# Perceiver block on 8 cores: cross-attention's value product in four column groups, with the output projection over both key halves

## The chip, the cores and the metric

The kernel runs on one Trainium2 chip, on all 8 of its cores, and the cores don't exchange anything. The metric is the device time of the slowest core, in microseconds. Each of the 8 cores works on one of the 4 batches, and two cores share a batch: they do nearly the same work and differ in the half of the columns of the last layer that they put out.

## What is computed

Six layers follow one another, each adding to `x` (4 batches of 128 rows of 512). The change lies in the fourth, a cross-attention with 16 heads of 32 from the 128 rows of `x` to 2048 rows of context:

```python
def _L1_xattn_ref(query, context, Wq, Wk, Wv, Wo):
    D_MODEL, N_HEADS = 512, 16
    D_HEAD = D_MODEL // N_HEADS
    Q = (query @ Wq.T).reshape(B, T_q, N_HEADS, D_HEAD)
    K = (context @ Wk.T).reshape(B, T_c, N_HEADS, D_HEAD)
    V = (context @ Wv.T).reshape(B, T_c, N_HEADS, D_HEAD)
    scores = jnp.einsum('bqhd,bkhd->bhqk', Q, K) / jnp.sqrt(D_HEAD)
    attn = jax.nn.softmax(scores, axis=-1)
    out = jnp.einsum('bhqk,bkhd->bqhd', attn, V).reshape(B, T_q, D)
    return out @ Wo.T

x = x + _L0_xattn_ref(ctx_1024, ctx_1024, _layernorm(x), mask, 32, ...)   # stage A
x = x + _L0_attn_ref(_layernorm(x), ...)                                  # stage B
x = x + _L0_ffn_ref(_layernorm(x), ...)                                   # stage C, 8 experts
x = x + _L1_xattn_ref(_layernorm(x), ctx_1024, ...)                       # stage D
x = x + _L1_attn_ref(_layernorm(x), ...)                                  # stage E
x = x + _L1_ffn_ref(_layernorm(x), ...)                                   # stage F, ternary weights
```

## The kernel before

It is one program with a hand-written instruction stream for each engine (SyncE, GpSimd, TensorE, ScalarE, VectorE) and semaphores between them. The order on each engine is the order in which its block is written, so nothing is scheduled by a tool. `bank(i)` is one of the eight 128x512 banks of PSUM, `ar(k, n)` and `tl(k, n)` are stretches of two large arenas in SBUF.

Stage D first projects keys and values from the context (`d_kt`, `d_v`) and the queries. Then it goes through the 16 heads, h = 0 to 15, with 4 pieces of 512 keys each:

- TensorE, `d_score(h, c)` (L824): one matmul for the scores of head h on piece c, into bank c. It waits until ScalarE has exponentiated the same piece of head h-1, since the bank is the same, and for c = 0 until the stacked keys of the head have landed.
- VectorE (L1722 to L1728): the maximum of each piece, then of the four, then the bias of the exponential (`d_nb`).
- ScalarE (L1244): four exponentials into `d_p`, with their row sums in `d_rs`.
- TensorE, `d_turn(h-1, c)` (L888): four transposes of exponentiated scores into one of banks 4, 5 and 7. ScalarE (L1002) or VectorE (L1715) copies each to `d_pt[h % 4]`, 16 blocks of 128 keys by 128 queries.
- TensorE, `d_mix_pair(q, part)` (L899), the value product of heads 2q and 2q+1: 16 matmuls, 8 key blocks times the two heads, each with 32 columns of `d_v` as weights. Head h writes the 32 partitions of column group h % 4 of bank 6, so a burst alternates between two groups. There are two bursts for each pair (`part`), one burst after the fourth score of each head from h = 3 on.
- `keep_clock(.., 2)` (L620) is two matmuls that nobody reads, ahead of the scores of each head.

Before a head's scores its keys are stacked: high part, low part, high part, 32 partitions each, by three DMAs from SBUF to SBUF on SyncE's queue (L530), into one of `NST` = 4 buffers `d_ks`. Head h waits for the low part of its group of four heads (`d_kld`) and for the scores of head h-4. Behind the stack of head 3 in the same queue stands the load of the output projection's weights `d_wo` (L533), behind that of head 15 the weights of stage E (L536 to L545) and of stage F (L549).

At the end of the stage VectorE sums `d_rs`, takes the reciprocals and spreads them over 32 columns for each head (`d_rx`, L1739 to L1741), TensorE transposes that (L920), VectorE copies it out of PSUM (L1744) and multiplies bank 6 by it (L1746). Four matmuls (`gemm`, L624) project the result with `d_wo`, and VectorE adds it to `x` (L1349).

Of the kernel before, what the change touches and what calls it, by code (L numbers as in the profile page):

```python
# [50 lines left out]
def build(nc, a, out, stages=LAST):  # L51
    ctx = ExitStack()
    with ctx:
# [36 lines left out]
        def ar(kb, n):  # L90
            return AR[:, kb * KB:(kb + n) * KB]
# [106 lines left out]
        d_wo = v3(ar(0, 8), KC)  # L198
# [174 lines left out]
        d_stacked = [sem(f"d_k_stacked{i}") for i in range(NST)]  # L373
        d_pj = sem("d_pj")
# [26 lines left out]
        fw_landed = [sem(f"f_w{i}_landed") for i in range(2)]  # L401
        fb_landed = sem("f_b_landed")
# [27 lines left out]
        def _(sp):  # L430
# [82 lines left out]
            if stages >= 4:  # L513
# [7 lines left out]
                for h in range(H0):  # L521
# [10 lines left out]
                    if h == 3:  # L532
                        sp.dma_start(d_wo, a["l1x_w"][3]).then_inc(w_landed[3], 16)  # L533
# [12 lines left out]
            if stages >= 6:  # L546

                for i in range(2):
                    sp.dma_start(f_wb[i], wq[:, wq_part[i]]).then_inc(fw_landed[i], 16)  # L549
                    if i == 0:  # L550
                        sp.dma_start(f_b1, a["l1f_b1"].partition_broadcast(P)).then_inc(fb_landed, 16)
                        sp.dma_start(f_b2, a["l1f_b2"].partition_broadcast(P)).then_inc(fb_landed, 16)
# [47 lines left out]
        def _(pe):  # L600
# [206 lines left out]
            if stages >= 4:  # L807
# [84 lines left out]
                def d_mix_pair(q, part):  # L892
# [26 lines left out]
                for g in range(KC):  # L919
                    last = pe.transpose(bank(1)[:, P * g:P * (g + 1)], d_rx[:, P * g:P * (g + 1)], ident[:, :])  # L920
                last.then_inc(d_rt, 1)
# [49 lines left out]
            if stages >= 6:  # L971
# [7 lines left out]
                pe.wait_ge(fw_landed[0], 16)  # L979
# [318 lines left out]
        def _(v):  # L1298
# [336 lines left out]
            if stages >= 4:  # L1635
# [82 lines left out]
                for h in range(H0):  # L1718
# [16 lines left out]
                    if h + 2 < NPC:  # L1735
                        d_low_keys(h + 2)
# [188 lines left out]
```

## Time and profile before

| what | value |
|---|---|
| median of 3 runs | 659.73 us (646.3 to 663.57) |
| the profiled execution | 650.13 us, span of its slowest core 647.9 us |
| spans of the 8 cores | 638.9 to 647.9 us |
| TensorE busy | 600.2 us, 93% of the span |
| VectorE, ScalarE busy | 456.5 us (70%), 373.6 us (58%) |
| granted clock, mean by core | 0.971 to 0.981 |

The span is the time from a core's first to its last instruction, and the profiled execution's own time is 2.2 us longer than it. The trace is of core 0, the slowest. A float32 matmul shows as two records in the trace, so a burst of the value product, 16 matmuls, is 32 records. The heads of stage D run from about 487 to 579 us of the span.

### The profile page before, as it was taken

What the parts mean: (1) busy time and instruction counts of PE and PEld (TensorE: products, weight loads), DVE (VectorE), ACT (ScalarE), POOL (GpSimd) and SP (SyncE); (2) the same over time, 40 slices, a digit from 0 to 9 for tenths busy, and PEclk for the clock granted to TensorE, in tenths of its full rate; (3) what the DMA queues carried; (4) which work ended last, traced back from release to release, by engine and by line L of the source; (5) the groups of instructions that cost most, each with busy time, mean ns of one, the idle gap of its engine ahead of it and who ended that gap; (6) DMA issues with size and microseconds to landing.
All of it is one profiled execution on the core that took longest, in us unless ns stands there. A gap on an engine that the chain in (4) does not pass through costs nothing.

```text
span 647.9 us, 9475 instructions; the slowest of 8 cores (638.9 to 647.9 us)
## 1 busy us (share of the span) xinstructions
PE 600.2 (93%) x3678; PEld 487.5 (75%) x3678; DVE 456.5 (70%) x658; ACT 373.6 (58%) x582; POOL 18.9 (3%) x50
## 2 busy tenths in 40 slices
PE   8997997998799999999999969999997899999987
PEld 7796976776554677888877768999965788869756
DVE  6557877667557869999988955227969588734845
ACT  3557775545238368777767735742238698833506
POOL 1000000000000000000000000111300000000000
PEclk9988999897999989999999989999999899999999
DMA  7976899767900599999999976753867886749600
GB/s 202 320 255 202 264 289 328 214 206 224 340 16 1 164 323 296 330 329 341 325 335 334 330 269 200 256 194 107 257 190 169 190 183 138 217 177 297 218 1 8
DMA packets 25594, 146.39 MB, mean 226 GB/s; under 512 B 4048, under 2 KB 4304, under 8 KB 11984
## 3 DMA queue, kind: packets, MB, share of 16 engines
q1 hardware_dynamic: 21712, 127.98, 64.5%
q0 software_dynamic: 3840, 17.83, 8.6%
q8 instruction: 29, 0.48, 0.3%
q14 instruction: 13, 0.11, 0.1%
HBM read 129.94 MB, written 3.28 MB: 206 GB/s over the span
## 4 chain that ended last, share of the span: by engine, by line
PE 52%; DMA 18%; DVE 17%; ACT 8%; issue 3%; SPq 1%; POOL 0%; ACTq 0%; DVEq 0%; POOLq 0%
DMA AR<-in_moe_w 10%; PE PS L632 8%; PE PS L633 7%; PE PS L634 7%; PE PS L624 7%; PE PS L899 4%; PE PS L888 4%; DMA AR<-in_ctx_n 3%; PE PS L705 3%; PE PS L620 2%; DMA AR<-in_w1t_f 2%; ACT RR L1002 2%; DMA AR<-in_w2t_f 2%; PE PS L824 2%; DVE RR L1546 1%
## 5 line engine op out<-in xcount | busy, mean ns | idle before, releaser
L632 PE MATMUL PS<-RR 128*128 128x256 f32 (+1 forms) x464 | 159.1, 343 | 8.2 <-DVE RR L1605 4.1
L633 PE MATMUL PS<-RR 128*128 128x256 f32 (+1 forms) x464 | 156.1, 336 | 0.0
L634 PE MATMUL PS<-RR 128*128 128x256 f32 (+1 forms) x464 | 155.8, 336 | 0.0
L632 PEld LDWEIGHTS PS<-RR 128*128 128x128 f32 x464 | 90.3, 195 | 22.2 <-issue 7.6
L1002 ACT ACTIVATE RR<-AR 128x1024 fp32r<-128x1024 f32 (+2 forms) x73 | 84.5, 1183 | 31.8 <-PE PS L634 17.7
L634 PEld LDWEIGHTS PS<-RR 128*128 128x128 f32 x464 | 90.3, 195 | 8.6
L633 PEld LDWEIGHTS PS<-RR 128*128 128x128 f32 x464 | 90.4, 195 | 7.9 <-issue 0.2
L1002 ACT ACTIVATE ARR<-AR 128x1024 fp32r<-128x1024 f32 (+1 forms) x54 | 60.9, 1146 | 13.1 <-PE PS L699 7.2
L1244 ACT ACTIVATE AR<-PS,d_nbias 128x512 f32<-128x512 f32 x64 | 43.1, 689 | 10.0 <-DVE d_nbias L1728 10.0
L1722 DVE TENSOR_REDUCE d_mx<-PS 128x1 f32<-128x512 f32 x64 | 41.5, 687 | 4.9 <-PE PS L824 4.9
L620 PE MATMUL PS<-ident 128*128 128x128 f32 x304 | 40.4, 288 | 2.6 <-POOL identb L574 2.4
L620 PEld LDWEIGHTS PS<-ident 128*128 128x128 f32 x304 | 38.7, 204 | 5.1 <-POOL identb L574 2.3
L1385 DVE TENSOR_TENSOR RR<-AR,RR 128x1024 fp32r<-128x1024 f32 x32 | 38.3, 1219 | 5.2 <-ACT RR L1002 5.1
L888 PE MATMUL PS<-ident,AR 128*128 128x128 f32 x256 | 40.0, 281 | 1.3 <-ACT AR L1002 0.7
L1002 ACT ACTIVATE AR<-PS 128x512 f32<-128x512 f32 (+1 forms) x46 | 26.1, 602 | 24.2 <-PE PS L634 19.0
L1551 DVE TENSOR_TENSOR ARR<-AR,ARR 128x1024 fp32r<-128x1024 f32 x32 | 38.9, 1216 | 0.5 <-ACT ARR L1002 0.5
L888 PEld LDWEIGHTS PS<-ident,AR 128*128 128x128 f32 x256 | 31.3, 143 | 8.5 <-issue 3.4
L824 PE MATMUL PS<-RR 96*128 96x512 f32 x64 | 31.1, 494 | 5.7 <-ACT AR L1244 3.0
L624 PE MATMUL PS<-AR,TL 128*128 128x512 f32 x72 | 31.3, 593 | 1.1 <-ACT TL L1002 1.1
L1546 DVE TENSOR_TENSOR RR<-AR,RR 128x2048 fp32r<-128x2048 f32 x14 | 32.0, 2284 | 0.0
L1009 ACT ACTIVATE root<-rstd 128x1 f32<-128x1 f32 (+1 forms) x9 | 1.8, 203 | 49.3 <-DVE rstd L1332 29.5
L1002 ACT ACTIVATE TL<-PS 128x512 f32<-128x512 f32 (+2 forms) x30 | 16.5, 574 | 21.2 <-PE PS L606 8.2
(245 smaller groups left out, 1058.0 us busy)
## 6 DMA issues: line engine op xcount, KB each, us to landing
AR<-in_ctx_t SPq DMA_DIRECT2D x20, 1024.0 KB, 8.7
AR<-in_moe_w SPq DMA_DIRECT2D x20, 1024.0 KB, 15.0
AR<-in_moe_w SPq DMA_DIRECT2D x32, 512.0 KB, 15.3
TL<-in_moe_w SPq DMA_DIRECT2D x12, 1024.0 KB, 14.1
AR<-in_ctx_n SPq DMA_DIRECT2D x11, 1024.0 KB, 10.2
RR<-AR SPq DMA_DIRECT2D x32, 256.0 KB, 5.1
AR<-in_l1a_w SPq DMA_DIRECT2D x3, 2048.0 KB, 10.3
TL<-in_ctx_n SPq DMA_DIRECT2D x5, 1024.0 KB, 9.3
```

The lines of the kernel that those rows point to most:

```text
L620: pe.matmul(bank(i)[:, 0:P], ident[:, :], ident[:, :], start=True, stop=True)
L624: last = pe.matmul(dst, lhs(i), rhs(i), start=(i == 0), stop=(i == k - 1))
L632: pe.matmul(dst, lh(i), rh(i), start=(i == 0), stop=False)
L633: pe.matmul(dst, lh(i), rl(i), start=False, stop=False)
L634: last = pe.matmul(dst, ll(i), rh(i), start=False, stop=(i == k - 1))
L824: pe.matmul(bank(c), d_qs[0:STACK, 4 * (h % 4) + h // 4, :], d_ks[h % NST][0:STACK, CH * c:CH * (c + 1)], start=True, stop=True).then_inc( ...
L888: last = pe.transpose(bank(TB[n % len(TB)])[:, P * j:P * (j + 1)], d_p[h % 2][:, CH * g + P * j:CH * g + P * (j + 1)], ident[:, :])
L1002: return act.activation(dst, src, ACT.Copy)
L1244: act.activation(d_p[h % 2][:, CH * c:CH * (c + 1)], bank(c), ACT.Exp, bias=d_nbias[:, h % 2:h % 2 + 1], scale=float(DH0) ** -0.5, accum_o ...
L1546: v.tensor_tensor(c_wl[u % NWS], c_w12[u % N12], c_wh[u % NWS].bitcast(F32), ALU.subtract) \
L1551: v.tensor_tensor(c_3l[u % 2], c_w3[u % N3], c_3h[u % 2].bitcast(F32), ALU.subtract).then_inc(c_3ld, 1)
L1722: v.tensor_reduce(mx[:, c:c + 1], bank(c), AX, ALU.max).then_inc(d_mxd, 1)
```

## The change

The value product of a burst is laid out over all four column groups: group i takes head 2q + i // 2 and of its keys the half i % 2, key blocks k or k + 8. Each pair of heads therefore gives two partial sums of 32 rows for each head, in two column groups, and four pairs fill bank 6. VectorE copies the bank out when heads 0 to 7 are done (at head 10, into `d_o0`), and heads 8 to 15 fill it again. The reciprocals are made for eight heads at a time (`d_invert`, at head 12 and at the end) and spread over 64 columns for each head. The output projection adds the two partial sums by contracting over both, with each weight row twice: `d_wo` is now two tiles, loaded by 16 DMAs of 32 partitions instead of one DMA, and the projection has 8 matmuls instead of 4. These loads stand behind the stack of head 15 and wait until every stack has landed. The loads of stage F now wait for `x_added`, since one of the new tiles lies where they write; some semaphores are shared.

```diff
-        d_wo = v3(ar(0, 8), KC)
+        d_wo = [v3(ar(0, 8), KC), v3(ar(96, 8), KC)]
+        d_o0 = X[:, 0, :]
+        d_rx0 = XO.rearrange("p a n -> p (a n)")
...
-                    if h == 3:
-                        sp.dma_start(d_wo, a["l1x_w"][3]).then_inc(w_landed[3], 16)
+                for i in range(NST):
+                    sp.wait_ge(d_stacked[i], 16 * 3 * H0 // NST)
+                for i in range(4):
+                    for odd in range(2):
+                        rows = slice(64 * odd + 32 * (i // 2), 64 * odd + 32 * (i // 2) + 32)
+                        for half in range(2):
+                            sp.dma_start(d_wo[half][32 * i:32 * i + 32, odd:KC:2, :],
+                                         a["l1x_w"][3][rows, 2 * half:2 * half + 2, :]) \
+                                .then_inc(w_landed[3] if i + odd + half == 0 else d_stacked[3], 16)
...
+                sp.wait_ge(x_added, X_D)
                 for i in range(2):
-                    sp.dma_start(f_wb[i], wq[:, wq_part[i]]).then_inc(fw_landed[i], 16)
+                    sp.dma_start(f_wb[i], wq[:, wq_part[i]]).then_inc(d_stacked[i], 16)
...
-                    for k in range(8 * part, 8 * part + 8):
-                        for h in (2 * q, 2 * q + 1):
-                            i = h % 4
-                            last = pe.matmul(bank(6)[32 * i:32 * i + 32, P * (h // 4):P * (h // 4 + 1)],
-                                             d_v[:, k, DH0 * h:DH0 * (h + 1)], d_pt[i][:, k, :],
-                                             start=(k == 0), stop=(k == 15))
+                    if (q, part) == (KC, 0):
+                        pe.wait_ge(d_o, 1)
+                    for k in range(4 * part, 4 * part + 4):
+                        for i in range(4):
+                            h, n = 2 * q + i // 2, k + 8 * (i % 2)
+                            last = pe.matmul(bank(6)[32 * i:32 * i + 32, P * (q % KC):P * (q % KC + 1)],
+                                             d_v[:, n, DH0 * h:DH0 * (h + 1)], d_pt[h % 4][:, n, :],
+                                             start=(k == 0), stop=(k == 7))
...
-                for c in range(NCH):
-                    d_turn(H0 - 1, c)
+                d_turn(H0 - 1, 0)
+                d_turn(H0 - 1, 1)
+                pe.wait_ge(d_rxd, 1)
+                d_turn_sums(d_rx0, 1)
+                d_turn(H0 - 1, 2)
+                d_turn(H0 - 1, 3)
                 d_mix_pair(H0 // 2 - 2, 1)
-                pe.wait_ge(d_rxd, 1)
...
+                pe.wait_ge(d_rxd, 2)
+                d_turn_sums(d_rx, 2)
                 d_mix_pair(H0 // 2 - 1, 0)
                 d_mix_pair(H0 // 2 - 1, 1)
-                pe.wait_ge(d_o, 1)
                 pe.wait_ge(w_landed[3], W_D)
-                gemm(bank(0), lambda i: d_xo[:, i, :], lambda i: d_wo[:, i, :], KC).then_inc(proj_done, 1)
+                pe.wait_ge(d_stacked[3], F_W + 16 * 15)
+                for half, xo in enumerate((v3(d_o0, KC), d_xo)):
+                    pe.wait_ge(d_o, 2 + half)
+                    for i in range(KC):
+                        last = pe.matmul(bank(0), xo[:, i, :], d_wo[half][:, i, :], start=(half == 0 and i == 0),
+                                         stop=(half == 1 and i == KC - 1))
+                last.then_inc(proj_done, 1)
...
+                    if h == 10:
+                        v.wait_ge(d_mix, KC)
+                        v.tensor_copy(d_o0, bank(6)).then_inc(d_o, 1)
+                    if h == 12:
+                        d_invert(0, d_rx0)
                 d_take(H0 - 1)
                 v.wait_ge(d_exp, 4 * H0)
-                link(v.tensor_reduce(d_ri[:, 0:H0], d_rs[:, :, :], AX, ALU.add))
...
+                d_invert(1, d_rx)
                 v.wait_ge(d_rt, 1)
-                link(v.tensor_copy(d_rx, bank(1)))
+                v.wait_ge(d_o, 1)
+                v.tensor_tensor(d_o0, d_o0, bank(1), ALU.mult).then_inc(d_o, 1)
+                v.wait_ge(d_rt, 2)
+                link(v.tensor_copy(d_rx, bank(2)))
                 v.wait_ge(d_mix, H0 // 2)
                 v.tensor_tensor(d_xo, v3(bank(6), KC), v3(d_rx, KC), ALU.mult).then_inc(d_o, 1)
```

The order of the instructions moves at three places. The first is SyncE's queue between the stacks of heads 3 and 4 (`RR<-TL` and `RR<-AR` are stacks, `in_l1x_w` here the projection's weights). Before:

```order
L530 DMA RR<-TL 32x2048 [waits d_pj,d_kl_done]
L530 DMA RR<-TL 32x2048 x2
L533 DMA AR<-in_l1x_w 128x2048
L530 DMA RR<-AR 32x2048 [waits d_s,d_kl_done]
L530 DMA RR<-AR 32x2048 x2
```

In the changed kernel, at the same place:

```order
L531 DMA RR<-TL 32x2048 [waits d_pj,d_kl_done]
L531 DMA RR<-TL 32x2048 x2
L531 DMA RR<-AR 32x2048 [waits d_s,d_kl_done]
L531 DMA RR<-AR 32x2048 x2
L531 DMA RR<-AR 32x2048 [waits d_s,d_kl_done]
```

The load between the two stacks is gone. The second place is the same queue behind the stack of head 15 (`in_l1a_w` are weights of stage E, `ternary_weights` of stage F). Before:

```order
L530 DMA RR<-AR 32x2048 x2
L536 DMA AR<-in_l1a_w 128x4096
L540 DMA AR<-in_l1a_w 128x4096 [waits q_stored2,d_s,q_stored1,q_stored0]
L542 DMA TL<-in_l1a_bv 128x1024 [waits d_mix]
L543 DMA TL<-in_l1a_bo 128x512
L544 DMA AR<-in_l1a_w 128x4096
L545 DMA AR<-in_l1a_wo 128x4096
L549 DMA AR<-ternary_weights 128x8192
```

In the changed kernel:

```order
L531 DMA RR<-AR 32x2048 x2
L539 DMA AR<-in_l1x_w 32x2x512 [waits d_k_stacked2,d_k_stacked3,d_k_stacked1,d_k_stacked0]
L539 DMA AR<-in_l1x_w 32x2x512 x15
L544 DMA AR<-in_l1a_w 128x4096
L548 DMA AR<-in_l1a_w 128x4096 [waits q_stored2,d_s,q_stored1,q_stored0]
L550 DMA TL<-in_l1a_bv 128x1024 [waits d_mix]
L551 DMA TL<-in_l1a_bo 128x512
L552 DMA AR<-in_l1a_w 128x4096
L553 DMA AR<-in_l1a_wo 128x4096
L558 DMA AR<-ternary_weights 128x8192 [waits x_added]
```

Sixteen small loads now stand ahead of all weights of stage E. The third place is TensorE's stream at the end of the stage (L888 are the transposes of head 15, L899 bursts of the value product, L920 the transposed reciprocals, L624 the projection). Before:

```order
L888 MATMUL PS<-ident,AR 128x128 [waits d_pte,d_exp]
L888 MATMUL PS<-ident,AR 128x128 x3
L899 MATMUL PS<-AR 32x128 [waits d_pto,d_pte]
L899 MATMUL PS<-AR 32x128 x15
L920 MATMUL PS<-ident,Y 128x128 [waits d_rx_done]
L920 MATMUL PS<-ident,Y 128x128 x3
L899 MATMUL PS<-TL,AR 32x128 [waits d_pto,d_pte]
L899 MATMUL PS<-TL,AR 32x128 x15
L899 MATMUL PS<-TL,AR 32x128 [waits d_pto,d_pte]
L899 MATMUL PS<-TL,AR 32x128 x15
L624 MATMUL PS<-AR,Y 128x512 [waits w3_landed,d_o]
L624 MATMUL PS<-AR,Y 128x512 x3
```

In the changed kernel (L910 is the value product, L928 the transposed reciprocals, L947 the projection):

```order
L910 MATMUL PS<-AR 32x128 [waits d_pto,d_pte]
L910 MATMUL PS<-AR 32x128 x15
L928 MATMUL PS<-ident,Y 128x128 [waits d_rx_done]
L928 MATMUL PS<-ident,Y 128x128 x3
L910 MATMUL PS<-TL,AR 32x128 [waits d_pto,d_pte]
L910 MATMUL PS<-TL,AR 32x128 x15
L910 MATMUL PS<-TL,AR 32x128 [waits d_pto,d_pte]
L910 MATMUL PS<-TL,AR 32x128 x15
L947 MATMUL PS<-AR,X 128x512 [waits d_o,d_k_stacked3,w3_landed]
L947 MATMUL PS<-AR,X 128x512 x3
L947 MATMUL PS<-AR,Y 128x512 [waits d_o]
L947 MATMUL PS<-AR,Y 128x512 x3
```

The projection has a second half, which alone waits for the last multiplication, and its first half waits for 16 loads instead of one. Four transposes of the first eight heads' reciprocals stand further up, among the transposes of head 15.

## Rows read from the trace of the kernel before

**Rows 1.** The page's first part: busy time and share of the span.

```profile
PE 600.2 (93%) x3678; PEld 487.5 (75%) x3678; DVE 456.5 (70%) x658; ACT 373.6 (58%) x582; POOL 18.9 (3%) x50
```

**Rows 2.** Busy us of PE, PEld, DVE, ACT, POOL in ten us of heads.

```profile
530.00:540.00 10.00, 10.00 (x111) 8.73 (x110) 8.28 (x17) 8.82 (x24) 0.00 (x0) 1.00 0.55 117
```

**Rows 3.** Timeline of PE, one head in the steady part: start, duration, instructions.

```profile
544.22 0.48 PE L824 MATMUL PS<-RR 96*128 96x512 f32 x1
...
546.65 1.94 PE L899 MATMUL PS<-AR 128*32 128x128 f32 x32
548.52 0.66 PE L888 MATMUL PS<-ident,AR 128*128 128x128 f32 x4
549.02 0.61 PE L620 MATMUL PS<-ident 128*128 128x128 f32 x4
549.38 0.48 PE L824 MATMUL PS<-RR 96*128 96x512 f32 x1
```

**Rows 4.** Timeline of ACT: first exponential of heads 2, 3, 4 and 15.

```profile
497.48 0.73 ACT L1244 ACTIVATE AR<-PS,d_nbias 128x512 f32<-128x512 f32 x1
...
502.08 0.69 ACT L1244 ACTIVATE AR<-PS,d_nbias 128x512 f32<-128x512 f32 x1 [0.22 <-DVE d_nbias L1728]
...
511.70 0.69 ACT L1244 ACTIVATE AR<-PS,d_nbias 128x512 f32<-128x512 f32 x1 [0.22 <-DVE d_nbias L1728]
...
568.53 0.69 ACT L1244 ACTIVATE AR<-PS,d_nbias 128x512 f32<-128x512 f32 x1 [0.74 <-DVE d_nbias L1728]
```

**Rows 5.** Timeline of PE in head 3: first and last score, first burst.

```profile
498.44 0.47 PE L824 MATMUL PS<-RR 96*128 96x512 f32 x1 [0.57 <-ACT AR L1244]
...
500.46 0.47 PE L824 MATMUL PS<-RR 96*128 96x512 f32 x1
...
500.87 1.94 PE L899 MATMUL PS<-AR 128*32 128x128 f32 x32
```

**Rows 6.** One burst's timeline, cut off at 541.61 and at 541.70.

```profile
541.49 0.30 PE L899 MATMUL PS<-TL,AR 128*32 128x128 f32 x2
541.49 0.41 PE L899 MATMUL PS<-TL,AR 128*32 128x128 f32 x4
```

**Rows 7.** Lines by form: full-width float32 matmuls of 128 columns.

```profile
L624 PE MATMUL PS<-XO,AR 128*128 128x128 f32 x160 | 18.3, 276 | 0.8 <-DVE XO L1345 0.8
```

**Rows 8.** Head 4's stack: SP's timeline, the chain, and the waits.

```profile
492.70 1.23 SPq L533 DMA_DIRECT2D AR<-in_l1x_w  x1
494.65 0.60 SPq L530 DMA_DIRECT2D RR<-AR  x1
...
498.12 8.33 DMA RR<-AR
...
PE PS L824 <- DMA RR<-AR: 2.7, 1, 2.7
```

**Rows 9.** SP's last stacks; issue durations, landing of L530; landing of L540.

```profile
553.70 1.24 SPq L536 DMA_DIRECT2D AR<-in_l1a_w  x1
...
L530 SPq DMA_DIRECT2D RR<-AR x32: 507/1214/2786, 494.6 to 552.4; - x32
DMA to landing us min/median/max: 2.9/5.0/10.9
...
DMA to landing us min/median/max: 7.7/7.7/7.7
```

**Rows 10.** End of the stage: timeline of PE and DVE.

```profile
574.97 3.69 PE L899 MATMUL PS<-TL,AR 128*32 128x128 f32 x64
579.52 3.70 PE L624 MATMUL PS<-AR,Y 128*128 128x512 f32 x8 [0.86 <-DVE Y L1746]
...
573.75 0.43 DVE L1741 COPY Y<-d_ri 128x512 f32<-128x512 f32 x1
578.77 0.69 DVE L1746 TENSOR_TENSOR Y<-PS,Y 128x512 f32<-128x512 f32 x1 [3.00 <-PE PS L899]
583.25 0.69 DVE L1349 TENSOR_TENSOR X<-X,PS 128x512 f32<-128x512 f32 x1 [3.79 <-PE PS L624]
```

More of the change, by code:

```diff
@@ L373, in build @@
         d_stacked = [sem(f"d_k_stacked{i}") for i in range(NST)]
+        F_W = 16 * 3 * H0 // NST
         d_pj = sem("d_pj")
@@ L399, in build @@
         e_zev = sem("e_zev")
-        fw_landed = [sem(f"f_w{i}_landed") for i in range(2)]
-        fb_landed = sem("f_b_landed")
         q_abs = sem("q_abs")
@@ L546, in _ @@
             if stages >= 6:
+                sp.wait_ge(x_added, X_D)
                 for i in range(2):
-                    sp.dma_start(f_wb[i], wq[:, wq_part[i]]).then_inc(fw_landed[i], 16)
+                    sp.dma_start(f_wb[i], wq[:, wq_part[i]]).then_inc(d_stacked[i], 16)
                     if i == 0:
-                        sp.dma_start(f_b1, a["l1f_b1"].partition_broadcast(P)).then_inc(fb_landed, 16)
-                        sp.dma_start(f_b2, a["l1f_b2"].partition_broadcast(P)).then_inc(fb_landed, 16)
+                        sp.dma_start(f_b1, a["l1f_b1"].partition_broadcast(P)).then_inc(d_stacked[2], 16)
+                        sp.dma_start(f_b2, a["l1f_b2"].partition_broadcast(P)).then_inc(d_stacked[2], 16)
             sp.wait_ge(x_added, (X_A, X_B, X_B, X_D, X_E, X_F)[stages - 1])
@@ L914, in _, with d_turn_sums @@
                         d_turn(h - 1, c)
-                for c in range(NCH):
-                    d_turn(H0 - 1, c)
+                def d_turn_sums(rx, b):
+                    for g in range(KC):
+                        last = pe.transpose(bank(b)[:, P * g:P * (g + 1)], rx[:, P * g:P * (g + 1)], ident[:, :])
+                    last.then_inc(d_rt, 1)
+                d_turn(H0 - 1, 0)
[4 more added lines that the diff above has]
+                d_turn(H0 - 1, 3)
                 d_mix_pair(H0 // 2 - 2, 1)
-                pe.wait_ge(d_rxd, 1)
-                for g in range(KC):
-                    last = pe.transpose(bank(1)[:, P * g:P * (g + 1)], d_rx[:, P * g:P * (g + 1)], ident[:, :])
-                last.then_inc(d_rt, 1)
+                pe.wait_ge(d_rxd, 2)
+                d_turn_sums(d_rx, 2)
                 d_mix_pair(H0 // 2 - 1, 0)
                 d_mix_pair(H0 // 2 - 1, 1)
-                pe.wait_ge(d_o, 1)
                 pe.wait_ge(w_landed[3], W_D)
-                gemm(bank(0), lambda i: d_xo[:, i, :], lambda i: d_wo[:, i, :], KC).then_inc(proj_done, 1)
+                pe.wait_ge(d_stacked[3], F_W + 16 * 15)
[5 more added lines that the diff above has]
+                last.then_inc(proj_done, 1)
             if stages >= 5:
@@ L978, in _ @@
                 pe.wait_ge(f_ytd, 1)
-                pe.wait_ge(fw_landed[0], 16)
+                pe.wait_ge(d_stacked[0], F_W + 16)
                 for f in range(4):
@@ L990, in _ @@
                     last.then_inc(f_t, 1)
-                pe.wait_ge(fw_landed[1], 16)
+                pe.wait_ge(d_stacked[1], F_W + 16)
                 for i in range(FC):
@@ L1716, in d_take, with d_invert @@
                                 .then_inc(d_pto, 1)
+                def d_invert(half, rx):
+                    heads = slice(8 * half, 8 * half + 8)
+                    if half == 0:
+                        v.wait_ge(d_exp, 4 * 8)
+                    link(v.tensor_reduce(d_ri[:, heads], d_rs[:, heads, :], AX, ALU.add))
+                    inverse = d_ri[:, H0 + 8 * half:H0 + 8 * half + 8]
+                    link(v.reciprocal(inverse, d_ri[:, heads]))
+                    v.tensor_copy(rx.rearrange("p (h d) -> p h d", h=8),
+                                  inverse.unsqueeze(2).broadcast_to([P, 8, 2 * DH0])).then_inc(d_rxd, 1)
                 for h in range(H0):
@@ L1817, in _ @@
                 v.tensor_scalar(f_yb, y_own, MAGIC, None, ALU.subtract).then_inc(f_ybd, 1)
-                v.wait_ge(fb_landed, 32)
+                v.wait_ge(d_stacked[2], F_W + 32)
                 link(v.tensor_scalar(f_x, x_own[:, 0:DH], side[:, 0:1], None, ALU.mult))
```

3 lines of the change are left out of this document (removed).

## The prediction

> **What bounds the kernel now.** I read the busy shares first: TensorE is busy for 93% of the span, the next engine for 70% [rows 1]. So a shorter stream on TensorE pays wherever TensorE really ends last, and the stage decides. In the heads of stage D TensorE is busy for 10.00 of ten microseconds, ScalarE for 8.82 and VectorE for 8.28 [rows 2]: TensorE is the bound there, but two others stand close behind it.
>
> The timeline of one head shows the loop: from the first score at 544.22 to the next head's at 549.38 are 5.16 us, and 1.87 of them pass between the start of the value product's burst (546.65) and the transposes behind it (548.52) [rows 3]. Over heads 4 to 15 ScalarE's first exponentials say the same: (568.53 - 511.70) / 11 = 5.17 us for each head [rows 4].
>
> Two earlier heads show what the loop takes when TensorE has no burst in it. Head 3's first exponential starts 502.08 - 497.48 = 4.60 us after head 2's [rows 4]. This is a ring through three engines: exponential, score into the freed bank (498.44, so 0.96 after the exponential), last score (500.46), maximum and bias, next exponential (502.08) [rows 4, 5]. It is the floor behind TensorE.
>
> Between heads 3 and 4 stand 511.70 - 502.08 = 9.62 us [rows 4], the largest hole of the stage. The waits name it: the scores of head 4 wait 2.7 us for their stacked keys, and on the chain a stacking DMA stands for 8.33 us, from 498.12 to 506.45 [rows 8]. In its queue the output projection's weights (L533, issued at 492.70) stand just ahead of that stack (494.65) [rows 8].
>
> **The burst.** A full-width float32 matmul of 128 columns takes two records of 18.3 / 160 = 0.114 us each [rows 7]. A burst has 32 records, so one after another it would take 3.65 us; it takes 1.87. Cut off at 541.61 its timeline has two records, at 541.70 four [rows 6]: they go in pairs, a new pair each 0.109 us or so (1.87 less the first fill of 0.13, over 16 pairs), one record in each of the two column groups. The change keeps 16 matmuls and 32 records and spreads them over four groups. If four records go where two went, there are 8 steps instead of 16: 8 x 0.109 + 0.13 = 1.00 us, 0.87 less. The other end of the bound is no overlap beyond two, 1.87 us as now. Nothing in this trace runs four groups at once. I take 1.00, because both groups run at the full pace of one, so what they share doesn't bind yet.
>
> Here a rule speaks against the change. The first two records of a burst already appear together, ahead of any pair that could have formed behind them [rows 6]. With the two records of one float32 matmul standing next to each other in one column group, this asks that the first record of the second matmul passes the second record of the first. The Trainium skill ("TensorE: Matmul & The Clock Gate", Part 3: Packing small matmuls) says that matmuls are "strict FIFO, no reordering" in start and end. By that rule four groups would overlap only at the border between one matmul and the next, just as two do, and the burst would stay at 1.87; by the row it is 1.00. I go by the row and keep the rule as a rival.
>
> **The heads.** From burst to next score TensorE now needs 549.38 - 546.65 = 2.73 us [rows 3]; less 0.87 it is 1.86. The floor's ring asks for that score 0.96 after the exponential of 502.08, at 503.04, and the burst there starts at 500.87: 2.17 us [rows 4, 5]. So TensorE drops out as the bound with 0.31 us to spare (any burst under 1.31 us will do), and the period falls to 4.60, not to 5.16 - 0.87 = 4.29. ScalarE's 8.82 of ten are 4.55 us for a head, VectorE's 8.28 are 4.27 [rows 2], both under 4.60 but ScalarE barely. Heads 5 to 15 gain 11 x (5.17 - 4.60) = 6.3 us. VectorE gets a copy of bank 6 (0.69, like the copies beside it) at head 10, where it has no low keys to make any more, and at head 12 a spread of 0.43 [rows 10] with two smaller instructions ahead of it; a tenth or two of the latter may show. Take 6.1.
>
> **The hole at head 4.** Without the weights ahead of it the stack of head 4 has only the stack of head 3 to follow. A stacking DMA lands 5.0 us after issue at the median [rows 9]. Issued from 494.65 and with some 0.6 us for each of the three, the last lands at about 501, and the loop asks for it at 503.04. So the period falls from 9.62 to 4.60: 5.0 us. The worst landing of 10.9 us [rows 9] would put it at 507, as now, and save nothing; that one is in this crowd itself, so I take the whole 5.0.
>
> **The end of the stage.** Before: the sixth pair's second burst, transposed reciprocals, two bursts from 574.97 to 578.66, the multiplication on VectorE, and the projection from 579.52 to 583.25 [rows 10]. Now the transposes wait for the spread reciprocals, which VectorE has at 573.75 + 0.43 = 574.18 [rows 10] whatever TensorE does; so the burst ahead of them gives nothing, and the transposes end near 574.8 instead of 575.0. The two last bursts take 1.87 together instead of 3.69 and end at about 576.7, 2.0 earlier. Then the projection: eight matmuls, twice 3.70 [rows 10], 7.0 with the ends overlapped, of which the first four need only the product that VectorE made long before. The last multiplication (0.69, with its waits 0.86) [rows 10] is hidden under them. So it ends at 583.7 against 583.25 now: 0.5 us later. The sums of the first eight heads are four transposes, 0.66 us at most by rows of their kind [rows 3], among the transposes of head 15, where TensorE waits for ScalarE's copies anyway.
>
> **The moved loads.** In the trace the queue is through with its stacks at 553.70 [rows 9]. At that point the heads have gained 5.0 + 5 x 0.57 = 7.8, so it becomes 545.9, and the wait for the last landing adds some 3.8: 549.7. Then 16 DMAs of 128 KB. A stack DMA costs the queue 0.51 us at least and 1.21 at the median, when bytes back up (256 KB each) [rows 9]; with half the bytes 0.6 is the nearest value. 549.7 + 9.6 + 2.9 for the shortest landing [rows 9] = 562.2. They are asked for at 576.7 less the 11.1 gained above, 565.6: in time, by 3.4 us. At 1.21 each they would come at 572.0 and cost 6.4. Behind them the first two weight tiles of stage E move 2 MB each in 7.7 us [rows 9], to about 567 and 575. The projection ends at 583.7 - 11.1 = 572.6, and a layer norm and the use of the first tile come before the second is asked for, so neither is late. The loads of stage F wait longer, but they are used a whole stage later.
>
> **The sum.** Heads 6.1, hole 5.0, end of the stage -0.5: 10.6 us off 650.13, the profiled execution, gives 639.5. The runs shown are 646.3, 659.73 and 663.57; with the profiled one the four have a median of 654.9. The sum off that is 644.3. I predict 644 for a median of runs like these. A measurement of this kernel tells about 2% from no change, and this is 1.6%.
>
> **Rivals.**
>
> Four groups are no faster than two, by strict order or because something they share is full. For it: no row shows four. Against it: the pairs of rows 6. Then the heads stay at 5.16, the hole still closes (5.0), and the projection's second half costs 2.6 without shorter bursts to pay for it: -2.4, so 652.5. Chance 0.15.
>
> The small loads come late by 3 to 7 us, because 64 pieces of 2 KB each cost the queue more than 0.8 us. For it: the median of 1.21. Against it: those are backed-up stacks of twice the bytes. Then 10.6 - 5 = 5.6 remain: 649. Chance 0.18.
>
> Slower than before: the same loads, with a price at which all is lost. 16 DMAs decide: 549.7 + 16c + 2.9 has to pass 565.6 + 10.6, so c has to be over 1.48 us. The dearest issue among the stacks took 2.79 [rows 9]; with that the projection would start 31 us late, and the time would be 675. Half of that, 660, is the likelier size. Chance 0.05.
>
> ScalarE, at 4.55 us in each head, becomes the bound of heads 5 to 9 with its high keys, and some tenths are lost in each: 646. Chance 0.12, little different from the forecast.
>
> The forecast itself has 0.5.
>
> **How the numbers follow.** The range takes the forecast on either kind of execution (639.5 less the error of a floor that could be a little lower, to 644.3) and reaches to the first rival's 652.5: 633 to 655. Faster by over 2% needs 13 us, which asks for heads under the floor or for a luckier set of runs: 0.25. Slower by over 2% is the third rival at its full size: 0.05. Within 2%: 0.7.
>
> **What the changed kernel's profile would show.** The first exponentials 4.6 us apart from head 3 on, with no 9.62 among them and no wait of the scores for a stack. Bursts of 1.0 us with four records in each step. Idle time on TensorE ahead of the scores, ended by ScalarE's exponential. The projection's eight matmuls without a wait for the loads of L539, the last of which is issued near 559. If the bursts are still 1.87, the first rival is right; if the projection waits for a DMA, the second or third.

## The result, and the profile after

The changed kernel takes 643.04 us (median of 4 runs, 634.87 to 652.77); the kernel before, over four runs in all, 653.01 (644.88 to 663.57). Their ratio is 0.985, with a 95% interval of 0.9805 to 0.9895; runs in which the cores of one die were granted a lower clock (two of the changed kernel's four, 650.08 and 652.77 us, against 634.87 and 635.99) are left out of the ratio but not of the medians, so no run took the 643.04 itself. A second comparison, on another chip, gave 639.01 against 649.79: 0.9822 (0.9794 to 0.985). The forecast was 644, within 2%.

The profiled execution is one of 635.99 us, and its trace is of core 4, the slowest. The page's first part, to be laid beside [rows 1]:

```profile
PE 586.5 (93%) x3689; PEld 474.0 (75%) x3690; DVE 456.8 (72%) x663; ACT 372.7 (59%) x582; POOL 19.0 (3%) x50
```

TensorE is busy for 13.7 us less. The span fell by 14.0 us, from 647.9 to 633.9. Not all of that is the change's: head 0's first exponential already comes 3.75 us earlier (483.69 against 487.44), after code that is the same in both kernels, on another core of another execution. So I measure the stage itself, from head 3's first exponential to VectorE's addition of the projection. Before it took 583.25 - 502.08 = 81.17 us [rows 4, 10]. The same two instructions after, from ScalarE's and VectorE's timelines (columns: start, duration, instruction, idle time before it and what ended it), with the exponentials of heads 4, 5 and 15 between:

```profile
498.33 0.69 ACT L1267 ACTIVATE AR<-PS,d_nbias 128x512 f32<-128x512 f32 x1 [0.22 <-DVE d_nbias L1762]
...
502.95 0.73 ACT L1267 ACTIVATE AR<-PS,d_nbias 128x512 f32<-128x512 f32 x1
...
507.55 0.69 ACT L1267 ACTIVATE AR<-PS,d_nbias 128x512 f32<-128x512 f32 x1 [0.22 <-DVE d_nbias L1762]
...
553.54 0.69 ACT L1267 ACTIVATE AR<-PS,d_nbias 128x512 f32<-128x512 f32 x1 [0.74 <-DVE d_nbias L1762]
...
568.81 0.69 DVE L1372 TENSOR_TENSOR X<-X,PS 128x512 f32<-128x512 f32 x1 [6.27 <-PE PS L947]
```

568.81 - 498.33 = 70.48 us, so 10.7 less. Head 4 comes 4.62 us after head 3 where it took 9.62 [rows 4], and heads 5 to 15 take (553.54 - 502.95) / 11 = 4.60 us each where they took 5.17.

TensorE's timeline of one head answers to [rows 3]; the last line is the same burst cut off at 497.24:

```profile
496.71 0.47 PE L833 MATMUL PS<-RR 96*128 96x512 f32 x1
497.12 1.08 PE L910 MATMUL PS<-AR 128*32 128x128 f32 x32
498.13 0.66 PE L897 MATMUL PS<-ident,AR 128*128 128x128 f32 x4
498.62 0.61 PE L629 MATMUL PS<-ident 128*128 128x128 f32 x4
499.25 0.47 PE L833 MATMUL PS<-RR 96*128 96x512 f32 x1
...
497.12 0.32 PE L910 MATMUL PS<-AR 128*32 128x128 f32 x4
```

The burst still has 32 records but gives way after 498.13 - 497.12 = 1.01 us, and four of them stand side by side at once where two did [rows 6]. Behind the last L629 TensorE now has a short rest before the score.

Where the margin went shows in ten microseconds of heads (busy us of PE, PEld, DVE, ACT, POOL), beside [rows 2], and in the waits from 498 to 553 us:

```profile
505.00:515.00 10.00, 9.85 (x120) 8.15 (x119) 9.38 (x20) 9.78 (x28) 0.00 (x0) 1.00 0.63 133
```

```profile
ACT AR L1267 <- DVE d_nbias L1762: 3.5, 9, 1.0
...
PE PS L833 <- ACT AR L1267: 0.2, 1, 0.2
```

Three engines are now nearly full: TensorE 9.85, ScalarE 9.78 and VectorE 9.38 of ten. No score waits for a stack any more, and the granted clock of the stretch (the 1.00 in its row) is the upper of TensorE's two levels.

The moved loads, from SyncE's queue (duration of issue: min/median/max, first and last start), and the end of the stage, from the timelines of TensorE and VectorE, which answer to [rows 9] and [rows 10]:

```profile
L539 SPq DMA_DIRECT2D AR<-in_l1x_w x16: 312/427/1796, 544.7 to 553.3; - x16
...
DMA to landing us min/median/max: 2.5/3.7/4.7
```

```profile
557.52 1.08 PE L910 MATMUL PS<-AR 128*32 128x128 f32 x32
559.16 0.66 PE L928 MATMUL PS<-ident,Y 128*128 128x128 f32 x4 [0.56 <-DVE Y L1749]
559.75 1.95 PE L910 MATMUL PS<-TL,AR 128*32 128x128 f32 x64
561.63 3.70 PE L947 MATMUL PS<-AR,X 128*128 128x512 f32 x8
565.17 3.60 PE L947 MATMUL PS<-AR,Y 128*128 128x512 f32 x8
...
558.68 0.43 DVE L1749 COPY Y<-d_ri 128x512 f32<-128x512 f32 x1
...
561.84 0.69 DVE L1785 TENSOR_TENSOR Y<-PS,Y 128x512 f32<-128x512 f32 x1 [1.29 <-PE PS L910]
```

The last load is issued at 553.3 and lands by 558.0 even at the slowest 4.7; the projection starts at 561.63 without a wait. The transposes of the sums wait for the spread reciprocals, the last two bursts run through, the last multiplication (561.84) lies under the projection's first half, and the projection itself takes twice as long as before.

### The profile page after: what moved, and what is told of

Its sections match the earlier page's. It is cut to its first block, busy times and chain, and to the rows that moved or that the text cites. A ratio compares the mean times of both kernels' runs of the same rounds, so it can differ in the third digit from the quotient of the medians.

```text
span 633.9 us, 9521 instructions; the slowest of 8 cores (625.3 to 633.9 us)
## 1 busy us (share of the span) xinstructions
PE 586.5 (93%) x3689; PEld 474.0 (75%) x3690; DVE 456.8 (72%) x663; ACT 372.7 (59%) x582; POOL 19.0 (3%) x50
## 4 chain that ended last, share of the span: by engine, by line
PE 58%; DVE 18%; DMA 12%; ACT 8%; issue 3%; ACTq 0%; DVEq 0%
PE PS L641 9%; PE PS L643 9%; PE PS L642 9%; PE PS L633 6%; DMA AR<-in_moe_w 5%; PE PS L897 4%; PE PS L714 2%; DMA AR<-in_w1t_f 2%; PE PS L833 2%; DMA AR<-in_w2t_f 2%; PE PS L910 2%; DMA AR<-in_ctx_n 2%; ACT RR L1025 2%; PE PS L706 1%; DVE RR L1569 1%
## 5 line engine op out<-in xcount | busy, mean ns | idle before, releaser
L629 PE MATMUL PS<-ident 128*128 128x128 f32 x304 | 39.5, 284 | 2.6 <-POOL identb L583 2.4
L629 PEld LDWEIGHTS PS<-ident 128*128 128x128 f32 x304 | 37.8, 200 | 5.2 <-POOL identb L583 2.4
L633 PE MATMUL PS<-AR,TL 128*128 128x512 f32 x72 | 31.3, 593 | 1.1 <-ACT TL L1025 1.1
L798 PE MATMUL PS<-ARR,XR 128*128 128x512 f32 x64 | 27.6, 432 | 0.9 <-DVE ARR L1574 0.9
```

The lines of the kernel that those rows point to most:

```text
L629: pe.matmul(bank(i)[:, 0:P], ident[:, :], ident[:, :], start=True, stop=True)
L633: last = pe.matmul(dst, lhs(i), rhs(i), start=(i == 0), stop=(i == k - 1))
```

## The experiments

Two of the three chips granted TensorE a lower clock in the rest of the program: mean 0.89 to 0.91 on all cores in the first batch (experiments 1 to 4), and on cores 0 to 3 in the second (5 to 8), where I read core 4. So the whole times are some 680 us there for the kernel before (679.81 and 683.42). The theories are judged by the heads and by the stage, and whole times are compared within a batch alone. The heads agree between cores to a few hundredths of a microsecond wherever no score waits for a stack. At the stage's end the granted clock was 0.81 on some cores (in experiment 3 on core 4, from 601.5 to 603.4), and their stretch is up to 0.9 us longer than that of the others. "The stage" is the stretch measured above: 81.2 before on core 0, 70.5 after on core 4. Over the cores it was 78.3 to 83.6 before, and 70.5 after on every one.

**1. The load alone** (in the kernel before).

```diff
-                    if h == 3:
-                        sp.dma_start(d_wo, a["l1x_w"][3]).then_inc(w_landed[3], 16)
+                sp.dma_start(d_wo, a["l1x_w"][3]).then_inc(w_landed[3], 16)
...
+                sp.wait_ge(w_landed[3], W_D)
                 sp.wait_ge(d_mix, H0 // 2)
```

> The kernel before with one edit: the single load of the projection's weights stands behind the stack of head 15 instead of head 3; groups and projection as before. Theory (the hole at head 4 is made by this load): the first exponential of head 4 comes 4.6 us after head 3's on every core, where it came 6.8 to 11.2 us after; the later heads stay at 5.17, the time from head 3's first exponential to the end of the projection falls from 81.2 us (78.3 to 83.6 by core) to 76.2, and the total by 4 to 6 us. Rival (the stacks themselves fill the DMA queues): the hole stays over 8 us and so does the total.

ScalarE's first exponentials of heads 3, 4 and 5 on core 0 (5.46 and 5.16 us apart, and within 0.01 the same on every core):

```profile
526.53 0.69 ACT L1244 ACTIVATE AR<-PS,d_nbias 128x512 f32<-128x512 f32 x1 [0.22 <-DVE d_nbias L1728]
...
531.99 0.69 ACT L1244 ACTIVATE AR<-PS,d_nbias 128x512 f32<-128x512 f32 x1 [0.51 <-DVE d_nbias L1728]
...
537.15 0.69 ACT L1244 ACTIVATE AR<-PS,d_nbias 128x512 f32<-128x512 f32 x1 [0.51 <-DVE d_nbias L1728]
```

The stage takes 76.64 us on all eight cores, where before it took 78.3 to 83.6, by core. So the load's place alone is worth 4.5 us on core 0 and 1.7 to 6.9 over the cores; the rest of the change is worth 6.2. In time: 674.14 against 679.81, ratio 0.9929 (0.9905 to 0.9952). Head 4 doesn't fall to the 4.60 that I gave it but to 5.46. Its first score comes 1.52 us after head 3's exponential, where the ring has 0.96: with the old bursts TensorE is late there too, by the 0.56 us that a burst of 1.87 is over the 1.31 that fits. Head 5, at 5.45 before, is then 5.16.

**2. The load back at its old place** (in the changed kernel).

```diff
+                    if h == 3:
+                        sp.dma_start(d_wo[0], a["l1x_w"][3]).then_inc(w_landed[3], 16)
                 for i in range(NST):
                     sp.wait_ge(d_stacked[i], 16 * 3 * H0 // NST)
+                sp.wait_ge(w_landed[3], W_D)
...
-                pe.wait_ge(w_landed[3], W_D)
+                pe.wait_ge(w_landed[3], W_D + 16)
...
-                pe.wait_ge(w_landed[3], W_E)
+                pe.wait_ge(w_landed[3], W_E + 16)
```

> The changed kernel with the 1 MB load put back between the stacks of heads 3 and 4; it is written over by the sixteen loads later, so the result doesn't change. Theory: the hole of head 4 comes back, 6.8 to 11.2 us between the first exponentials of heads 3 and 4 by core, all others stay at 4.60, and the total rises by 4 to 6 us. Rival (the faster heads or the emptier queue had closed the hole): 4.6 us as in the changed kernel.

On core 1: SyncE's queue, a piece of the chain, the first score of head 4, and busy times and granted clock (0.50) while head 4's scores run.

```profile
516.89 1.23 SPq L534 DMA_DIRECT2D AR<-in_l1x_w  x1
518.77 7.54 SPq L531 DMA_DIRECT2D RR<-AR  x7
...
521.25 10.62 DMA RR<-AR
...
531.90 0.79 PE L836 MATMUL PS<-RR 96*128 96x512 f32 x1 [4.80 <-DMA RR<-AR]
...
531.90:536.00 4.10, 4.09 (x16) 3.55 (x16) 2.08 (x3) 1.20 (x2) 0.00 (x0) 0.50 1.01 232
```

The hole is back on every core, at 8.0 to 11.5 us for head 4 (core 1: 11.48). The later heads keep 4.60, but for head 5, which takes 4.8 to 5.3 on three cores. The ratio is 0.9932 (0.9906 to 0.9958). Experiments 1 and 2 show from both sides that one load of 1 MB ahead of the three stacks of one head makes the hole, 3.4 to 6.9 us of it over the 4.60.

Not all of that is waiting for the keys. The same place in the kernel before, on core 0:

```profile
506.50 0.80 PE L824 MATMUL PS<-RR 96*128 96x512 f32 x1 [2.66 <-DMA RR<-AR]
...
506.50:509.50 3.00, 3.00 (x11) 2.61 (x12) 1.38 (x2) 0.63 (x2) 0.00 (x0) 0.50 0.97 221
```

TensorE idles for 2.66 us, and when the keys have landed its granted clock is 0.50, the lower of its two levels (1.2 GHz instead of 2.4). The first score comes at 506.50 instead of 503.04 [rows 4, 5], 3.46 us late. From it to head 4's first exponential are 5.20 us where head 3 has 3.64 [rows 4, 5]: 1.56 more, at half the clock. The two make the 5.0. The fall came on seven of the eight cores of the kernel before and on all eight here, after idle times of 1.80 to 4.80 us; core 4 of the kernel before, which idled for 1.41, kept the full clock and has the shortest hole (6.82). Here the keys are 1.7 to 4.7 us late, and the clock adds 0.9 to 2.1.

**3 and 4. The order of the burst's matmuls.** The same sixteen matmuls in the same four groups: first groups 0 and 1, then 2 and 3; or one group after another.

```diff
-                    for k in range(4 * part, 4 * part + 4):
-                        for i in range(4):
+                    for k, i in [(k, i) for two in ((0, 1), (2, 3)) for k in range(4 * part, 4 * part + 4) for i in two]:
+                        if True:
```

```diff
-                    for k in range(4 * part, 4 * part + 4):
-                        for i in range(4):
+                    for i in range(4):
+                        for k in range(4 * part, 4 * part + 4):
```

> The changed kernel with the same 16 matmuls of each burst in another order: groups 0 and 1 alternate for eight matmuls, then groups 2 and 3. Theory (a burst's time is the number of steps, a step holds one record of each group that has one next in line): 16 steps, 1.87 us, and TensorE bounds the heads at 5.16 us again. Rival (TensorE looks past 16 records of two groups and starts the other two): the burst stays near 1.0 us and the heads at 4.60.

> The changed kernel with each burst in the order of the groups: all four matmuls of group 0, then of 1, 2 and 3. If nothing is passed (strict order), 32 steps less the three borders, 3.3 to 3.6 us, and heads of 6.7 us. If TensorE looks a whole group of 8 records ahead, two groups overlap and the burst takes about 1.9 us; if it looks past all 24, it takes 1.0 us. I expect a number in between, 2 to 3 us.

The pairs' timeline of TensorE, one burst whole, and then cut off at 543.20 and 543.30 (the count at the end of each row is what had started):

```profile
542.77 1.54 PE L910 MATMUL PS<-TL,AR 128*32 128x128 f32 x32
542.77 0.63 PE L910 MATMUL PS<-TL,AR 128*32 128x128 f32 x8
542.77 0.78 PE L910 MATMUL PS<-TL,AR 128*32 128x128 f32 x12
```

The same with one group after another, whole, cut off at 540.58 and at 540.64:

```profile
540.12 2.46 PE L910 MATMUL PS<-TL,AR 128*32 128x128 f32 x32
540.12 0.62 PE L910 MATMUL PS<-TL,AR 128*32 128x128 f32 x4
540.12 0.76 PE L910 MATMUL PS<-TL,AR 128*32 128x128 f32 x6
```

Both bursts come out between the theories. The pairs take 1.54 us by the timeline, where the changed kernel's has 1.08 and the one before 1.94; group by group it is 2.46. The record starts tell why. With pairs, the first four steps of 0.109 us start two records each, and then four start at once (x8, x12): the first records of groups 2 and 3, while groups 0 and 1 still have three records each to start. For four steps all four groups run, then the last two alone: 12 steps instead of 16 or 8. Group by group, four records go alone, and with the fifth the first of group 1 starts, again with three of group 0 still to come. So TensorE started a record of another column group ahead of three waiting records of each group before it (six in all with the pairs), and not ahead of four. The trace doesn't name a record's group; that is read from the counts. The first four records of group 0 start one by one, which also shows that the two records of one float32 matmul don't go side by side. Whether TensorE looks past the waiting records, or hands all records out in order to a short queue for each group, these runs can't tell. The loop follows the burst: 4.79 and 5.65 us for a head, 73.5 (on cores at the full clock) and 86.5 us for the stage.

**5 and 6. How much room TensorE has.** One idle matmul more in each head, and two.

```diff
-                        keep_clock(TB[n % len(TB)], 2)
+                        keep_clock(TB[n % len(TB)], 3)
```

> The changed kernel with three idle matmuls ahead of each head's scores instead of two, 0.22 us more on TensorE in each head. Theory (TensorE is not the bound of the heads any more and has 0.2 to 0.3 us to spare): heads stay at 4.60 us, at most 4.65. Rival (TensorE is still the bound): 4.82.

> The changed kernel with four idle matmuls, 0.44 us more in each head. Theory: beyond the spare time, so TensorE binds again and heads take 4.60 + 0.44 - 0.25 = 4.79 us. Rival (TensorE bound all along): 5.04. Rival (spare time of more than 0.44): 4.60.

Each idle matmul costs TensorE 0.22 us, two records that start 0.11 apart. With one more (x6 records, and the score that follows) the heads stay at 4.60 and the stage at 70.46; from TensorE's timeline:

```profile
518.03 0.83 PE L629 MATMUL PS<-ident 128*128 128x128 f32 x6
518.66 0.47 PE L833 MATMUL PS<-RR 96*128 96x512 f32 x1
```

With two more the heads take 4.75 and the stage 72.31. ScalarE's first exponentials of two heads, on core 4:

```profile
511.20 0.69 ACT L1267 ACTIVATE AR<-PS,d_nbias 128x512 f32<-128x512 f32 x1 [0.22 <-DVE d_nbias L1762]
...
515.95 0.69 ACT L1267 ACTIVATE AR<-PS,d_nbias 128x512 f32<-128x512 f32 x1
```

Of 0.44 us added 0.15 show, so TensorE had 0.29 to spare.

**7. What a load costs the queue.** The same 2 MB in 64 loads of 32 KB instead of 16 of 128 KB.

```diff
-                            sp.dma_start(d_wo[half][32 * i:32 * i + 32, odd:KC:2, :],
-                                         a["l1x_w"][3][rows, 2 * half:2 * half + 2, :]) \
...
+                            for r in range(2):
+                                for s in (0, 16):
...
+                                    sp.dma_start(d_wo[half][32 * i + s:32 * i + s + 16, odd + 2 * r, :],
+                                                 a["l1x_w"][3][row:row + 16, 2 * half + r, :]) \
...
-                pe.wait_ge(d_stacked[3], F_W + 16 * 15)
+                pe.wait_ge(d_stacked[3], F_W + 16 * 63)
```

> The changed kernel with the same 2 MB of projection weights in 64 loads of 32 KB instead of 16 of 128 KB, behind the same wait. Theory (the queue pays for each load, 0.43 us, not for its bytes): 27.5 us of issuing, the last one lands about 13 us after the last burst, and the projection waits that long: its end comes 13 us later, the total 649. Rival (the queue pays for bytes): no wait, the total unchanged.

SyncE's queue and TensorE's timeline on core 4:

```profile
L541 SPq DMA_DIRECT2D AR<-in_l1x_w x64: 310/420/1443, 542.2 to 573.5; - x64
...
DMA to landing us min/median/max: 1.7/1.8/2.9
```

```profile
575.41 5.43 PE L949 MATMUL PS<-AR,X 128*128 128x512 f32 x8 [16.22 <-issue]
```

A quarter of the bytes costs nearly the same issue: 0.42 us against 0.43 at the median. From first to last the loads are 31.3 / 63 = 0.50 us apart, against (553.3 - 544.7) / 15 = 0.57 with 128 KB. The last of them is issued at 573.5, lands 1.8 us later, and the projection starts at 575.41 after 16.22 us of idling. The stage takes 88.5 us, 18.0 more, where I had expected 13. The late start is 16.3 of the 18.0, more than 13 because the loads are spaced wider than their issue alone. The other 1.7 are the clock again: behind the idling the granted clock is 0.51 from 575.4 to 579.0, and the projection's first half takes 5.43 us where it took 3.70. Loads that come late are the mechanism of the second and the third rival.

**8. A shorter ring.** The scale goes into the matrix that makes the queries, so that VectorE gets the bias from the four maxima in one instruction instead of two.

```diff
-                                       bias=d_nbias[:, h % 2:h % 2 + 1], scale=float(DH0) ** -0.5,
+                                       bias=d_nbias[:, h % 2:h % 2 + 1], scale=1.0,
...
-                            v.tensor_copy(d_pick[:, :, DH0 * r:DH0 * (r + 1)], v3(ident[:, :], 4))
+                            v.tensor_scalar(d_pick[:, :, DH0 * r:DH0 * (r + 1)], v3(ident[:, :], 4), float(DH0) ** -0.5, None, ALU.mult)
...
-                    v.tensor_reduce(mx[:, 4:5], mx[:, 0:4], AX, ALU.max).then_inc(d_mxd, 1)
...
-                    v.tensor_scalar(d_nbias[:, h % 2:h % 2 + 1], mx[:, 4:5], -float(DH0) ** -0.5, None,
-                                    ALU.mult).then_inc(d_nb, 1)
+                    v.tensor_reduce(d_nbias[:, h % 2:h % 2 + 1], mx[:, 0:4], AX, ALU.max, negate=True).then_inc(d_nb, 1)
```

> The changed kernel with the bias of the exponential in one instruction of VectorE instead of two: the scale goes into the matrix that picks the queries, and the maximum over the four pieces is taken with its sign turned. Theory (the ring exponential, score, maximum, bias binds the heads): 0.19 us less in each head, 4.41, where ScalarE can follow; heads 4 to 9, where it copies keys as well and is busy for 4.55, gain less; 1.3 to 2.5 us in all. Rival (an engine's own work binds): heads stay at 4.60.

The stage takes 69.16 us on core 4, 1.3 less. The heads now alternate, 4.61 and 4.41, up to head 9, and take 4.37 after that. ScalarE's and VectorE's timelines of one head of 4.61 (503.90 to 508.51), on core 4:

```profile
505.90 0.69 ACT L1267 ACTIVATE AR<-PS,d_nbias 128x512 f32<-128x512 f32 x1
...
506.57 1.58 ACT L1025 ACTIVATE AR<-PS 128x512 f32<-128x512 f32 x3
508.00 0.67 ACT L1025 ACTIVATE AR<-AR 128x512 fp32r<-128x512 f32 x1
508.51 0.73 ACT L1267 ACTIVATE AR<-PS,d_nbias 128x512 f32<-128x512 f32 x1
...
505.19 0.68 DVE L1728 TENSOR_TENSOR RR<-AR 128x512 fp32r<-128x512 f32 x1
505.79 2.48 DVE L1756 TENSOR_REDUCE d_mx<-PS 128x1 f32<-128x512 f32 x4
508.30 0.16 DVE L1760 TENSOR_REDUCE d_nbias<-d_mx 128x1 f32<-128x4 f32 x1
```

Neither engine rests here. In this head ScalarE copies three banks and makes the high keys, and the next exponential starts the moment it is free, just when the bias is there too. So the floor of 4.60 was two things within 0.02 us of each other: in one head of two the ring, which gives 0.2 when it gets shorter, and in the other one ScalarE and VectorE with work of their own, up to head 9, where the work on keys ends.

**9 and 10. The changed kernel again, and one that puts the findings together:** the one-step bias, the first eight heads' reciprocals moved from head 12 (4.78 us lay between its first exponential and head 13's) to behind head 15's bias, ahead of the copies of head 15's banks, and the first two of the projection's eight matmuls placed where TensorE waits for the last reciprocals.

```diff
                 d_mix_pair(H0 // 2 - 2, 1)
+                pe.wait_ge(w_landed[3], W_D)
+                pe.wait_ge(d_stacked[3], F_W + 16 * 15)
+                pe.wait_ge(d_o, 2)
+                for i in range(2):
+                    pe.matmul(bank(0), v3(d_o0, KC)[:, i, :], d_wo[0][:, i, :], start=(i == 0), stop=False)
                 pe.wait_ge(d_rxd, 2)
...
-                    if h == 12:
-                        d_invert(0, d_rx0)
-                d_take(H0 - 1)
-                v.wait_ge(d_exp, 4 * H0)
-                d_invert(1, d_rx)
+                d_invert(0, d_rx0)
...
+                d_take(H0 - 1)
+                v.wait_ge(d_exp, 4 * H0)
+                d_invert(1, d_rx)
```

> The changed kernel unaltered, on the chip and beside the runs of the kernel that follows. 1.5% under the kernel before, heads at 4.60 us, 70.5 us from head 3's first exponential to the end of the projection.

> The changed kernel with the one-step bias, with the first reciprocals moved from head 12 to behind the last head, where VectorE waits, and with two of the projection's first four matmuls placed where TensorE waits 0.56 us for the last reciprocals. Theory: 1.3 us from the ring, 0.2 from head 13 (4.78 becomes 4.37), 0.5 from the projection, 68.4 us from head 3's first exponential to the end of the projection instead of 70.5, and 0.3% of the total. Rival (the two matmuls only move the wait behind the transposed reciprocals, and the first reciprocals come too late for TensorE): 69.2 us or more.

The changed kernel: 639.01 (6 runs), stage 70.5 on all cores. The combined one: 637.10 (5 runs, 636.41 to 637.70), ratio to the kernel before 0.9804 (0.9781 to 0.9826), and the stage takes 68.5 to 69.8 us by core. Its heads take 4.44 on average, and 4.36 lie between the exponentials of heads 12 and 13. The two ratios, 0.9804 and 0.9822, have intervals that overlap: no difference that these runs can tell, though the stage's own stretch is shorter on every core. It was to be 68.4, or 69.2 and more if the rival held. Four cores lie near the first (68.5 to 68.8) and four in the range of the second (69.2 to 69.8), but not for the reason that I gave the rival. What is missing stands in TensorE's timeline on core 2, with VectorE's product and the sixteen loads below it:

```profile
559.53 1.96 PE L942 MATMUL PS<-AR,X 128*128 128x512 f32 x4 [1.35 <-issue]
...
556.43 0.69 DVE L1777 TENSOR_TENSOR X<-X,PS 128x512 f32<-128x512 f32 x1 [1.14 <-PE PS L928]
...
L539 SPq DMA_DIRECT2D AR<-in_l1x_w x16: 312/427/1251, 545.8 to 553.9; - x16
...
DMA to landing us min/median/max: 2.4/4.6/5.6
```

The burst ahead of the two early matmuls is through at 558.18 and the product that they need at 557.12, so the 1.35 us are not for these. The loads are what remains: the last is issued at 553.9, and 553.9 + 5.6, the slowest landing, is 559.5, when TensorE goes on. On each of the eight cores the two matmuls start 0.09 us after the last of the sixteen loads has landed. They are asked for before the last two bursts now, and in a stage that has become shorter. On every core TensorE idles there, 0.3 to 1.6 us: the work that hid the 16 loads in the changed kernel is used up.

## Why the prediction was right, and where it was not

**The burst** was put at 1.00 us and takes 1.01. The pairs of [rows 6] had told it. The rule of the Trainium skill that I had weighed against the row ("TensorE: Matmul & The Clock Gate", Part 3: Packing small matmuls: matmuls are "strict FIFO, no reordering") would have left it at 1.87. The trace disagrees with it: x4 in the first 0.12 us, and in experiments 3 and 4 the first record of a later column group starts with three earlier records of each other group still waiting, one whole matmul and half of another. The first rival (652.5) falls with it.

**The heads** were to fall to 4.60 and no lower, with 0.31 us to spare on TensorE. They take 4.60, and experiments 5 and 6 give 0.29. The sign that I had named for it, idle time ended by ScalarE's exponential, stands only once in the waits (0.2 us); these two experiments are what shows it. Heads 5 to 15 gain 56.83 - 50.59 = 6.24 us (6.1 expected). The reason was incomplete. I named the ring alone as the floor; experiment 8 shows that in every second head up to 9 ScalarE, and with it VectorE, has no gap either. My mean of 4.55 us for ScalarE averaged over heads with two bank copies and heads with three. So the fourth rival (ScalarE as the bound) is half true and costs 0.02 us in such a head; it set a limit to what comes next, not to this change.

**The hole at head 4** was to give 5.0 us and gives 9.62 - 4.62 = 5.00, from core 0 before and core 4 after (4.62 on every core). Experiments 1 and 2 show that the load ahead of the stack made it. The size came out because I took the whole of the measured period; the account of it was incomplete. I named the late landing alone. It made 3.46 us, and TensorE's lower clock behind the wait made 1.56: it comes and goes with the wait. Taken alone the load is worth 4.5, since head 4 then meets the long burst. The size is core 0's: before, head 4 took 6.8 to 11.2 us by core, so the stage's gain over the cores lies between 7.8 and 13.1, with a mean of 10.9. Since the time is that of the slowest core, that 10.6 was the right size is in part luck: core 0 was both the core shown and near this mean.

**The end of the stage** was to cost 0.5. From head 15's first exponential to the addition are 568.81 - 553.54 = 15.27 us against 583.25 - 568.53 = 14.72 [rows 4, 10]: 0.55.

**The moved loads** were in time, as said, though no term of that sum was exact. I took 9.6 us for issuing all sixteen, from 549.7; it took 8.95, from 544.65. Of those 5 us the execution shown was 4 ahead (the weights are asked for at 561.63, not at 565.6), and 1 is the queue's. The slowest landing was 4.7 where I took the shortest, 2.9. So 561.6 - 558.0 = 3.6 us were to spare where I had said 3.4 (2.3 to 4.0 over the cores), with errors of 0.7, 1 and 1.8 us that nearly cancel: that agreement is luck. The last issue is at 553.3, and not near 559. The second and third rivals didn't come about; experiment 7 shows their mechanism to be real at four times the loads, and the combined kernel of experiment 10 meets it with sixteen.

**The sum** was 10.6 us for the stage, and it is 5.00 + 6.24 - 0.55 = 10.7. The medians of the two comparisons fell by 10.0 and 10.8. The profiled execution fell by 14.1, of which 3.4 are not the change's. That the 644 lies 1 us from the median is partly luck: it is the sum off the median of the runs shown, and off the profiled execution the same sum gives 639.5. What the sum was about is the difference.

## What to carry to other kernels

When a loop's bound is to be shortened, look for an iteration of the same trace in which it didn't bind: its period is the floor, and the gain is the present period less that floor, not what the engine saves. Then count each other engine's work in each kind of iteration and not on average, since the next limit may hold in every second one. Of small loads count the issues, not the bytes, and put no large load ahead of a small one that a loop is about to wait for: TensorE loses the wait, and may then run on at the lower clock.

## What the runs showed of the hardware

- A float32 matmul record of one column group started ahead of three waiting records of each group before it, and not ahead of four. Interleaved over four groups, 32 records of 128 columns took 1.01 us; over two 1.87; in four groups but issued by pairs 1.54 and group by group 2.46 by the timeline (where the first two are 1.08 and 1.94).
- After idling for 1.80 to 4.80 us behind late keys TensorE was granted 0.50 of its clock (1.2 GHz) for some or all of the four scores that followed, on 15 of 16 cores of two runs with the hole; after 1.41 us, on the sixteenth, it kept 1.00. On core 0 the head took 1.56 us more by it, on top of 3.46 of lateness.
- Issuing a load from SyncE's queue took 0.42 us for 32 KB and 0.43 us for 128 KB, at the median; in a row they were 0.50 and 0.57 us apart. The stacking copies of 256 KB took 1.2 us each.
- On two of the three chips of the experiments the mean granted clock of the kernel before was 0.88 to 0.91, on all cores or on one die, against 0.97 to 0.99 in most executions on the third, and the same kernel took 680 to 683 us there against 650. The changed kernel's heads took 4.60 us on all of them (on the first in experiment 2, from head 6 on).
